# A long convolution by three sums over even and odd chunks, with one read of x and a plain last group

## The diff under test

With F the filter blocks at even distances and G those at odd ones, and the chunks ordered 0, 2, 4, 6, 1, 3, 5, 7, three sums are made, each over four distances d = 0 to 3 and at most four chunks: a middle sum of the even blocks with the pair sums x[even] + x[odd], one with the even half negated and other blocks added to it for the even output chunks, and one for the odd chunks. Before the second and third, ScalarE copies the middle sum from the channel's first PSUM bank to its second, and both banks go on accumulating. The Toeplitz blocks of the differences (`toe_g`) are read from further rows that the filter's tables now make by a subtraction; the filter is written twice to DRAM, each copy feeding 64 partitions. GpSimd makes the pair sums, ScalarE and VectorE split them. x is read once, into four buffers. The skip D is added by VectorE instead of by a matmul, and the weights are multiplied on ScalarE instead of VectorE. The separate code for the last group goes: the loops run two or three groups longer.

```diff
+ORDER = tuple(range(0, NC, 2)) + tuple(range(1, NC, 2))
+NK = 2 * NA + 2
+ROW = P + NK * NI
...
+            def load_evens(g, k, j):
+                if not (isinstance(g, int) and g == 0):
+                    sp.wait_ge(middle_done, 2 * g + j - 1)
+                sp.wait_ge(filter_written, 32 * g + 32)
+                for c in range(HALF):
...
+                    for part in range(2):
+                        sp.dma_start(toe_f[j][:, part, c, :].bitcast(F32), toeplitz(k, j, part, P + 2 * P * c, P))\
...
+            def load_steps(g, k, j):
...
+                for part in range(2):
+                    sp.dma_start(toe_g[slot][:, part, :, :].rearrange("p c i -> p (c i)").bitcast(F32),
+                                 toeplitz(k, j, part, 2 * P + L, L)).then_inc(g_loaded[slot], 16)
+            def load_x(g, k):
+                sp.wait_ge(final, 2 * g - 6)
+                sp.dma_start(us[k % 4][:, :, :, :], x[g]).then_inc(x_loaded[k % 4], 16)
...
+            def add_pairs(g, it, k, j):
+                pool.wait_ge(x_loaded[k % 4], loads(it, k))
...
+                nc.gpsimd.tensor_tensor(pairs[j][:, :, :], us[k % 4][:, 0:HALF, j, :],
+                                        us[k % 4][:, HALF:NC, j, :], ALU.add).then_inc(s_ready[j], 1)
...
             def group(g, it, k):                        # GpSimd
+                if there(g - 3):
+                    residual(g - 3, it, k - 3, 0)
+                if there(g) and not (isinstance(g, int) and g == 0):
+                    add_pairs(g, it, k, 0)
+                    add_pairs(g, it, k, 1)
+                if there(g - 3):
+                    residual(g - 3, it, k - 3, 1)
...
+            def copy_middle(g, j):                      # ScalarE
+                act.wait_ge(middle_done, 2 * g + j + 1)
...
+                nc.scalar.activation(y[j][:, HALF:NC, :], y[j][:, 0:HALF, :], ACT.Copy).then_inc(copied, 1)
+            def scale_weights(g):
...
+                for j in range(2):
+                    ins = nc.scalar.activation(weight2[:, j, :, :], kept[:, j, :].unsqueeze(1).broadcast_to([P, 2, E]),
+                                               ACT.Copy, scale=rsum[:, j:j + 1])
...
+            def split(g, k, j):                         # VectorE
+                dve.wait_ge(u_hi_ready[j], g + 1)
+                lo, hi = u_lo[k % 2][:, :, j, :], u_hi[k % 2][:, :, j, :].bitcast(F32)
+                nc.vector.tensor_tensor(lo[:, 0:HALF, :], us[k % 4][:, 0:HALF, j, :], hi[:, 0:HALF, :], ALU.subtract)
+                nc.vector.scalar_tensor_tensor(lo[:, HALF:NC, :], us[k % 4][:, HALF:NC, j, :], -1.0, hi[:, HALF:NC, :],
+                                               ALU.mult, ALU.subtract).then_inc(u_lo_ready[j], 1)
+            def split_pairs(g, j):
+                dve.wait_ge(s_hi_ready[j], g + 1)
+                nc.vector.tensor_tensor(s_lo[j][:, :, :], pairs[j][:, :, :], s_hi[j][:, :, :].bitcast(F32),
+                                        ALU.subtract).then_inc(s_lo_ready[j], 1)
...
-                    ins = nc.tensor.matmul(filter_p[:, j * NI:j * NI + 1], ident[:, 0:NA],
-                                           dsk[:, bass.ts(2 * g + j, 1)], start=False, stop=True)
...
+            def terms(first, into, tiles, hi, lo):      # TensorE
+                work = [(d, p) for d in range(HALF) for p in range(3)]
+                for n, (d, p) in enumerate(work):
+                    part, moving = ((0, hi), (0, lo), (1, hi))[p]
+                    ins = nc.tensor.matmul(into[:, d:HALF, :], tiles(part, d), moving[:, 0:HALF - d, :],
+                                           start=first and n == 0, stop=n == len(work) - 1,
...
             def group(g, it, k):
-                convolve(g, it, k, 0, 0)
+                if there(g):
+                    middle(g, 0)
...
                     weight_sums(g - 2)
                     bias(g - 2, 0)
-                convolve(g, it, k, 0, 1)
                 if there(g - 1):
                     tokens(g - 1)
+                if there(g):
+                    evens(g, it, k, 0)
+                    odds(g, k, 0)
+                    middle(g, 1)
                 if there(g - 2):
                     bias(g - 2, 1)
-                convolve(g, it, k, 1, 0)
+                if there(g):
+                    evens(g, it, k, 1)
                 if there(g + 2):
                     filters_of(g + 2, it, k + 2)
-                convolve(g, it, k, 1, 1)
+                if there(g):
+                    odds(g, k, 1)
...
-            run(pe, group, G - 1)
...
-            convolve(*last, 1, 1, begin=3)
-            last_weights(0)
-            last_logits(1)
...
+            run(pe, group, G + 2)
```

More of the change, by code:

```diff
@@ L74, in sem, with toeplitz @@
             return ctx.enter_context(nc.semaphore(name))
[L77 to L82, removed]
+        filters = nc.dram_tensor("filters", [2, UNROLL * 4, ROW], F32, kind="Internal").ap()
+        def toeplitz(k, j, part, at, cols):
+            row = 4 * (k % UNROLL) + 2 * j + part
+            return bass.AP(filters.tensor, filters.offset + row * ROW + at,
+                           [[UNROLL * 4 * ROW - HALF_P, 2], [-1, HALF_P], [1, cols]])
+        us = [sb(f"us{i}", [P, NC, 2, B]) for i in range(4)]
         u_hi = [sb(f"u_hi{i}", [P, NC, 2, B], F32R) for i in range(2)]
         u_lo = [sb(f"u_lo{i}", [P, NC, 2, B], F32R) for i in range(2)]
-        toe = [sb(f"toe{i}", [P, 2, L], F32R) for i in range(4)]
+        pairs = [sb(f"pairs{i}", [P, HALF, B]) for i in range(2)]
+        s_hi = [sb(f"s_hi{i}", [P, HALF, B], F32R) for i in range(2)]
+        s_lo = [sb(f"s_lo{i}", [P, HALF, B], F32R) for i in range(2)]
+        toe_f = [sb(f"toe_f{i}", [P, 2, HALF, P], F32R) for i in range(2)]
+        toe_g = [sb(f"toe_g{i}", [P, 2, NC, P], F32R) for i in range(4)]
         zs = [sb(f"zs{i}", [P, NC, 2, B]) for i in range(4)]
@@ L145, in build @@
         wsum_p = bank_s[:, 0:256]
[L146 to L156, removed]
+        filter_p = bank_s[0:NK, 256:384]
+        x_loaded = [sem(f"x_loaded{i}") for i in range(4)]
+        first_loaded = sem("first_loaded")
+        f_loaded = [sem(f"f_loaded{i}") for i in range(2)]
+        g_loaded = [sem(f"g_loaded{i}") for i in range(4)]
         out_stored = [sem(f"out_stored{i}") for i in range(4)]
         modes_loaded = sem("modes_loaded")
+        skip_loaded = sem("skip_loaded")
+        skip_step = sem("skip_step")
         steps_loaded = sem("steps_loaded")
@@ L169, in build @@
         turns_ready = sem("turns_ready")
-        head_pool = [sem(f"head_pool{i}") for i in range(2)]
+        head_pool = sem("head_pool")
         head_dve = [sem(f"head_dve{i}") for i in range(2)]
@@ L179, in build @@
         filter_mm = sem("filter_mm")
+        k_skipped = sem("k_skipped")
         k_hi_ready = sem("k_hi_ready")
         k_lo_ready = sem("k_lo_ready")
-        u_hi_ready = sem("u_hi_ready")
-        u_lo_ready = sem("u_lo_ready")
-        conv_half = sem("conv_half")
+        s_ready = [sem(f"s_ready{i}") for i in range(2)]
+        s_hi_ready = [sem(f"s_hi_ready{i}") for i in range(2)]
+        s_lo_ready = [sem(f"s_lo_ready{i}") for i in range(2)]
+        u_hi_ready = [sem(f"u_hi_ready{i}") for i in range(2)]
+        u_lo_ready = [sem(f"u_lo_ready{i}") for i in range(2)]
+        middle_done = sem("middle_done")
+        copied = sem("copied")
+        even_done = sem("even_done")
+        odd_done = sem("odd_done")
+        idle_done = sem("idle_done")
         z_half = sem("z_half")
@@ L243, in write_filter @@
-            def write_filter(g):
+            for copy in range(2):
+                sp.dma_start(filters[copy, :, 0:P], zeros[:, :]).then_inc(pad_written, 16)
+            def write_filter(g, k):
                 sp.wait_ge(k_lo_ready, g + 1)
[L245 to L265, removed]
+                rows = slice(4 * (k % UNROLL), 4 * (k % UNROLL) + 4)
@@ new lines, in write_filter @@
+                for copy in range(2):
+                    sp.dma_start(filters[copy, rows, P:ROW].rearrange("r (a i) -> a r i", a=NK),
+                                 k_parts[:, :, :, :].bitcast(F32).rearrange("a s t i -> a (s t) i"))\
+                      .then_inc(filter_written, 16)
+            def load_evens(g, k, j):
[3 more added lines that the diff above has]
+                for c in range(HALF):
+                    early = isinstance(g, int) and g == 0 and j == 0 and c == 0
+                    for part in range(2):
+                        sp.dma_start(toe_f[j][:, part, c, :].bitcast(F32), toeplitz(k, j, part, P + 2 * P * c, P))\
+                          .then_inc(first_loaded if early else f_loaded[j], 16)
@@ new lines, in load_steps @@
+            def load_steps(g, k, j):
+                slot = (2 * k + j) % 4
+                if not (isinstance(g, int) and g < 2):
+                    sp.wait_ge(odd_done, 2 * g + j - 3)
+                sp.wait_ge(filter_written, 32 * g + 32)
+                for part in range(2):
```

(195 more changed lines are left out.)

365 lines of the change are left out of this document (122 added, 243 removed).

## What the kernel has to compute

```python
K = 2.0 * einsum('hn,hnl->hl', Ct, exp(dtA[:, :, None] * arange(1024))).real     # 64 x 1024
y = irfft(rfft(u, n=2048) * rfft(K, n=2048), n=2048)[..., :1024]                 # causal convolution
y = (y + u * D[:, None]) * (arange(1024) < length[:, None])[:, None, :]
logits = y @ router_weight.T + router_bias                                       # 128*64 tokens, 64 experts
scores = softmax(logits); w_dense = the 8 largest scores of a token, others 0
out = x + y * w_dense.sum(-1, keepdims=True) + w_dense @ expert_bias
```

## Where the time went without the edit

| | |
|---|---|
| median of 3 runs | 628.03 us (627.97 to 628.07) |
| profiled execution, its span | 628.96 us, 627.1 us |
| TensorE matmul, busy | 597.9 us (95%), 3795 instructions |
| TensorE weight load, busy | 498.6 us (80%) |
| VectorE, busy | 523.8 us (84%) |
| ScalarE, busy | 155.4 us (25%) |
| GpSimd, busy | 208.8 us (33%); of it adding x (L331) 149.5 us, mean 2412 ns |
| DMA | 169.80 MB, 71.8% of 16 engines' span, 271 GB/s |
| chain that ended last | TensorE 93%, VectorE 5%; convolution (L930) 68% |

### One profiled run, no edit

How to read it: one execution, slowest core, us unless ns; L and a number is a source line. 1 busy time by engine, 2 the same in 40 slices (tenths; PEclk the granted TensorE clock), 3 DMA queues, 4 the chain that set the end, 5 groups by cost and what they waited for, 6 DMA issues and landing times.

```text
span 627.1 us, 10771 instructions
## 1 busy us (share of the span) xinstructions
PE 597.9 (95%) x3795; PEld 498.6 (80%) x3795; DVE 523.8 (84%) x899; ACT 155.4 (25%) x304; POOL 208.8 (33%) x117
## 2 busy tenths in 40 slices
PE   0599999999999999999999999999999999999996
PEld 0488888888888888888888888888888888888884
DVE  7885987989788997899879897889978998787875
ACT  4122421233122422214212331224222142122010
POOL 3350226123541226332262235422263322222334
PEclk9989999999999999999999999999999999999999
DMA  6467647788776777887677798777778876686943
GB/s 214 152 234 270 253 154 283 292 319 333 275 295 262 262 288 299 334 302 268 266 265 282 299 332 308 268 261 267 282 295 332 309 272 263 224 316 240 383 143 134
DMA packets 35941, 169.80 MB, mean 271 GB/s; under 512 B 5843, under 2 KB 6867, under 8 KB 23763
## 3 DMA queue, kind: packets, MB, share of 16 engines
q1 hardware_dynamic: 35922, 169.56, 71.8%
HBM read 135.40 MB, written 34.14 MB: 270 GB/s over the span
## 4 chain that ended last, share of the span: by engine, by line
PE 93%; DVE 5%; POOL 1%; issue 0%; DMA 0%; ACT 0%; DVEq 0%
PE y L930 68%; PE bank_t L944 9%; PE bias_p L987 5%; PE bias_p L989 5%; PE bank_s L896 2%; PE bank_s L974 2%; PE bank_t L953 1%; PE bank_t L963 1%; DVE cx L512 1%; DVE cx L506 1%; DVE cx L509 0%; DVE zs L794 0%; POOL ph L315 0%; DMA md<-in_modes 0%; DVE ph L529 0%
## 5 line engine op out<-in xcount | busy, mean ns | idle before, releaser
L930 PE MATMUL y<-u_hi,toe 128*128 128x512 f32 (+3 forms) x1536 | 414.3, 346 | 1.5 <-DMA toe<-filters 1.5
L930 PEld LDWEIGHTS y<-u_hi,toe 128*128 128x128 f32 x1536 | 271.3, 190 | 25.3 <-DMA toe<-filters 2.4
L331 POOL TENSOR_TENSOR zs<-zs,xs 128x1024 f32<-128x1024 f32 x62 | 149.5, 2412 | 385.4 <-DVE zs L738 375.1
L930 PE MATMUL y<-u_lo,toe 128*128 128x512 f32 (+3 forms) x768 | 266.1, 355 | 0.0
L930 PEld LDWEIGHTS y<-u_lo,toe 128*128 128x128 f32 x768 | 145.4, 189 | 16.5
L680 DVE TENSOR_TENSOR zs<-y,mask 128x512 f32<-128x512 f32 x128 | 87.9, 687 | 77.1 <-PE y L930 76.4
L738 DVE TENSOR_TENSOR zs<-zs,bias_p 128x1024 f32<-128x1024 f32 x62 | 75.4, 1216 | 1.1
L670 DVE TENSOR_TENSOR u_lo<-us,u_hi 128x2048 fp32r<-128x2048 f32 x32 | 75.6, 2363 | 0.0
L729 DVE TENSOR_TENSOR zs<-zs,bank_s 128x1024 f32<-128x1024 f32 x62 | 74.9, 1209 | 0.5 <-PE bank_s L974 0.5
L715 DVE TENSOR_TENSOR weight<-kept,rsum 128x256 f32<-128x256 f32 x31 | 73.7, 2376 | 1.1
L458 ACT ACTIVATE escore<-token,neg_max 128x64 f32<-128x64 f32 x62 | 21.1, 341 | 196.9 <-DVE neg_max L698 196.9
(11 more groups left out here) (127 smaller groups left out, 406.4 us busy)
## 6 DMA issues: line engine op xcount, KB each, us to landing
toe<-filters SPq DMA_DIRECT2D x63, 1024.0 KB, 7.4
us<-in_x_rev SPq DMA_DIRECT2D x32, 1024.0 KB, 13.8
xs<-in_x SPq DMA_DIRECT2D x32, 1024.0 KB, 12.0
out_dram<-zs SPq DMA_DIRECT2D x31, 1024.0 KB, 10.3
out_dram<-zs SPq DMA_DIRECT2D x2, 512.0 KB, 2.7
ebt<-in_expert_bias SPq DMA_DIRECT2D x1, 512.0 KB, 5.3
filters<-k_parts SPq DMA_DIRECT2D x32, 16.0 KB, 1.5
toe<-filters SPq DMA_DIRECT2D x1, 512.0 KB, 5.4
```

The lines of the kernel that those rows point to most:

```text
L331: nc.gpsimd.tensor_tensor(zs[k % 4][:, cs, :, :], zs[k % 4][:, cs, :, :], xs[k % 2][:, cs, :, :], ALU.add).then_inc(final, 1)
L930: ins = nc.tensor.matmul(y[j][:, lo:hi, :], toe[slot][:, part, d * P:(d + 1) * P], u[:, lo - d:hi - d, j, :], start=(n == 0), stop=(n == l ...
```

## Timing with the edit

Change in run time: +270.2%.

The changed kernel takes 2325.91 us (median of 4 runs, 2324.54 to 2327.35), 3.702 times the time before (95% interval 3.696 to 3.709).

What follows compares the result with a forecast made beforehand. The prediction took TensorE to bound the kernel: 628 us, minus 46 for shorter groups, plus 9 for the end, 3 for the head and 2 for VectorE's waits, gives 596 us, range 582 to 620.

Steps and rivals of the forecast that it cites:

- terms for TensorE: Groups on TensorE: from 18.26 us to about 16.8 us each, 46 us saved over 31 groups.
- the end: After the last convolution matmul: 13.9 us before, an estimated 9 us more without the hand-interleaved last group.
- the head: Start of the kernel: sums of pairs and a second filter copy add perhaps 3 us.
- the strongest way to a slower kernel: GpSimd's sums stall VectorE's splits, or the x load closes a loop: 19 us a group, about 660 us; slower had 0.07.
- GpSimd beside VectorE: GpSimd's added sums stall VectorE's splits as the additions stalled the weights; with 19 us a group, about 660 us.
- a loop of the x load: The x load, now waiting for a group's last addition, closes a loop with the pairs; 19 us a group, about 660 us.
- VectorE's waits: VectorE, close to the limit, gains splits and more, shorter instructions: 2 us added for waits, mostly beside the path.
- 2.01 us for each of the three sums: Convolution of a channel on TensorE: three sums shaped like the present first half, 6.03 us instead of 6.67 us.
- The plain last group: Last group: logits, top 8, weights, scalings, mixes and two GpSimd additions in a row, an estimated 9 us more.

## Review

### Why the prediction was wrong

**The main cause.** The change was forecast at 596 us and took 2325.91 us because its Toeplitz blocks reach the core by two of the 16 DMA engines. Each block is read from two copies of the filter in DRAM, by an address pattern whose first dimension is 2 (copies), then 64 partitions, then a row; the pattern before led with 128 partitions. While such blocks are read the DMA share is 0.13 to 0.14 of 16 engines, at 43 to 53 GB/s, against 321 to 415 GB/s for x and the output in the same trace; each of the two engines moves some 26 GB/s, as one of the sixteen does. A group has 3.15 MB of blocks and takes 71.0 us instead of 18.26. With the blocks read from one copy by a pattern that leads with 128 partitions, and nothing else changed but the order of their rows, the kernel took 689.41 us; with only the larger blocks read so, 1233.51 us; and the kernel before, given loads in the two-copy form, took 1751.77 us instead of 628. The number of loads, the short rows and the negative step between partitions are ruled out as main causes by these three: the first two runs keep the many loads and the short rows, and the third has neither short rows nor a negative step. That reading from two places in DRAM is itself slow was not tried by a run of its own; the unchanged rate of each engine speaks against it.

**The step that failed.** The forecast added up terms for TensorE, the end, the head and VectorE, and had none for the Toeplitz loads, nor a reason for leaving them out; TensorE's matmuls were to follow each other without a gap as before. At the measured rates these loads take 64 us of a group's 71.0 (an estimate: 2.10 MB at 53 GB/s and 1.05 MB at 43 GB/s), and TensorE waits for them. The bytes stayed nearly the same (169.80 MB before, 171.50 after). What they go through did not, and that stood in the code of the change, in the first number of the address pattern. What the prediction named as the strongest way to a slower kernel, GpSimd beside VectorE or a loop of the x load, was priced at 660 us and was not this.

**VectorE's waits were too small.** The prediction added 2 us for them and held that they lie mostly beside the path. With both the load pattern and the number of loads mended (128 partitions first, 12 instead of 24 transfers a group) the kernel still took 640.43 us, 1.018 times the time before; a group took 18.4 us on average (loads of x from 72.6 to 569.5 us, 27 groups), where 16.8 had been forecast. There neg_max, an operation of VectorE on two elements a partition, takes 1.62 us on average against 0.17 before, and in the rows from 300 to 345 us it ends with GpSimd's addition of x. With seven eighths of these additions left out as well the time was 610.63 us and a group 17.3 us (72.8 to 523.3 us, 26 groups). So 30 us of the gap to the forecast come from GpSimd's additions: of the 33.7 us between the two profiled spans 3.7 lie behind the last convolution matmul and the rest in the groups, with VectorE 47.5 us less busy, 28.9 of them in neg_max. The loop of the x load, which the prediction named beside it, does not show: with both loads mended GpSimd's pair sums wait 9.4 us in all for x.

The change moved the weights' product, which before took 2.38 us for 256 elements beside these additions and 0.29 us for 128 at the end, to ScalarE; another operation of VectorE now meets the same additions. The Trainium skill says that the two engines share SBUF interfaces, with contention for VectorE's instructions in a 2-port perf mode or with two SBUF inputs ("GPSIMD Engine Reference", "1. Specifications"). The splits, with two SBUF inputs, agree (0.69 us alone, up to 2.32 us beside GpSimd), and so do VectorE's sums with one input in PSUM, which take 1.21 us on average with the full additions and with the small ones; no run here shows in which mode neg_max runs, whose end at 307.90 us is that of the addition, 307.88.

**A cost that the prediction did not see.** Loading the blocks at even distances by 16 transfers of 64 KB a group, rather than 4 of 256 KB, holds the issuing queue: with the address pattern mended and 16 such loads its loop was 19.1 us, 8.6 of them spent on issuing these, and going to 4 took the time from 689.41 to 640.43 us.

**What held.** The forecast of 2.01 us for each of the three sums, counted from its start to the start of what follows, was near: with mended loads and small additions one takes 1.92 us (306.19 to 308.11 us). The plain last group was forecast to take 9 us more than the 13.9 us that passed before from the last convolution matmul to the end. It came to 23.4 us with the small additions (585.5 to 608.9 us), 9.5 us more, and to 27.1 us with the whole ones (615.5 to 642.6 us), 13 us more. The head was put at 3 us and cost 4.6: the first convolution matmul after the warm-up starts at 30.8 us in the run with mended loads, against 26.2 us before.

**What stays open.** The runs with blocks read by 128 partitions take a block's rows in the opposite order and so sum other values than the reference; no run has these times and the reference's sums. The filter's write, whose pattern leads with 34, was not tested alone. Some 15 us remain between 610.63 us and the forecast even with the small additions; most of it lies in the groups (17.3 us instead of 16.8, about 16 us over 31 groups, an estimate), and its cause stays open. The two runs at 1233.51 and 1751.77 us were made once. The mean clock of 0.65 goes with TensorE's waits: after waits of 15.10 and 7.79 us the clock was at 0.50, and with all block loads mended the mean is 0.938 or more.

### What to carry to other kernels

Read the first number of every transfer's address pattern, on the DRAM side too: with 2 there, two of 16 engines moved the blocks at 43 to 53 GB/s; loads of x and stores of the output, which lead with 128, had all of them, at up to 415. Where the profile showed idle engines, a chain through the issuing queue and a DMA share near 0.13, that was the place to look, before bytes, rows or waits. In a forecast, a rewritten load needs a term of its own even if the bytes are the same; and moving one operation away from a collision moves the collision to the next operation.

### What the runs showed of the hardware

- Per engine the rate is much the same however many work: 53 GB/s over 2 is 26.5 GB/s, 415 GB/s over 16 is 26 GB/s. Rows of 512 bytes lost about a fifth of it (43 against 53 GB/s).
- Slow transfers ahead hold the engine that issues the next ones: a load of 1 MB that took 0.33 us to issue before took 8.94 us here, and a load of 64 KB 1.45 us in the median, against 0.43 us with the blocks spread over all engines.
- An operation of VectorE on two elements lasted until the addition of GpSimd beside it had ended: 1.60 us in place of 0.17.
